# Alternating the two layers' products within a unit of an expert feed-forward, and ScalarE's parts in natural order

## The chip, the cores and the metric

The kernel runs on one core of one Trainium2 chip. The metric is the device time of one execution in microseconds; before the change the median of three runs is 390.2 us (389.4 to 390.35). A core has five engines that run side by side, each with its own queue of instructions: TensorE (PE, matrix products, with the weight loads PEld), VectorE (DVE), ScalarE (ACT), GpSimd (POOL) and SyncE (SP, which issues DMAs). They wait for one another by semaphores alone.

## The reference, cut to what matters

2048 tokens of 128 features pass an n-gram embedding with an encoder, an attention with a Taylor feature map, and then the feed-forward of eight experts, which the change touches. Each expert keeps the 1024 tokens of largest router probability:

```
logits = x_flat @ Wr;  probs = softmax(logits, axis=0)
vals, idx = top_k(probs.T, 1024)
h = gelu(einsum('ecd,edf->ecf', x_flat[idx], W1) + b1[:, None, :])
out_e = einsum('ecf,efd->ecd', h, W2) + b2[:, None, :]
output = zeros.at[idx].add(vals[..., None] * out_e)
```

W1 is 128 x 512 and W2 512 x 128 for each expert; all is float32.

## The kernel before

The embedding and the attention run over eight sequences of 256 tokens (186 us). Then comes the feed-forward. The kernel gathers no tokens: it computes every expert for all 2048 tokens and multiplies each result by a weight that is zero where the expert did not choose the token. The weights come from a threshold that VectorE looks for meanwhile.

**Units.** The work is cut into 16 units: unit u is expert u // 2 on one half of the tokens (1024). In a unit the 512 hidden features are four parts f of 128. A float32 product is three products of split operands (high x high, low x high, high x low; lines L1190 to L1192 in `products`), on two halves of 512 tokens, so six matmuls for each of these:

- H(u,f) is `hidden(u, f)`: layer 1 for part f, from x_hi and x_lo, into one of two pairs of PSUM banks in turn. It waits for the Gelu two parts before (`hid_ready`), which frees its banks.
- O(u,f) is `output(u, f)`: layer 2 for part f, from hid_hi and hid_lo, summed over the four parts into `ps_out`, of which there is one. It waits for `low_ready`, and for f = 0 also for `o_taken`: the sum of unit u-1 has been read.

ScalarE does, for each part, the Gelu G(u,f) (`gelu`, L609, PSUM to `hid`, three slots) and the copy C(u,f) (`high_hidden`, L617, `hid` rounded into `hid_hi`). VectorE does L(u,f) (`low_hidden`, L878, `hid_lo` = `hid` - `hid_hi`). So a part passes H, G, C, L, O.

**The sum of a unit.** In units 0 to 7 the token weights aren't known, and ScalarE moves the sum into `arena`: `hold(u)` (L623), after O(u,3). In units 8 to 15 VectorE reads it and multiplies it by the weights: `weigh_output` (L966, into `part`), `add_part` (L976) adds it to `acc`, and `weigh_held` and `add_held` (L985 or L988, and L996) do the same for what was held.

**Beside it.** In units 1 to 5 VectorE looks for the threshold, two digits a unit: `count_candidates` (L917, seven compares), a small matmul on TensorE (`sum_counts`, L1307), `take_digit` (L924 to L930). In unit 6 `token_weights` ends the search, and SP sends the weights through DRAM into `w_bc`. In every even unit but the last ScalarE rounds an expert's weights (`high_weights`, L553 and L555), and POOL subtracts (`low_weights`, L449 and L451, the "split").

**What sets the order.** Each engine's order is written out by hand. TensorE's loop over u = 1 to 15 issues H(u,0) O(u-1,2) O(u-1,3) H(u,1) H(u,2) O(u,0) H(u,3) O(u,1), with a small matmul of the search in two places. ScalarE's loop issues G0 C0 hold G1 G2 C1 C2 G3 [weights] C3. VectorE's issues L0 to L3 in order with the search, or from unit 8 on with L0, weigh_output, weigh_held, L1, L2, add_part, L3, add_held.

Of the kernel before, what the change touches and what calls it, by code (L numbers as in the profile page):

```python
# [64 lines left out]
def lm_layer(nc, windows, x_flat, table, gates, byte_emb_t, enc_byte_t, enc_ngram_t, b_enc,  # L65
             wq_t, wk_t, wv_t, wo_t, w_router, w1, b1_t, w2, b2_t, out):
    ctx = ExitStack()
    with ctx:
# [324 lines left out]
        def _(pool):  # L393
# [36 lines left out]
            for group, ((first, end), _) in enumerate(HASH_GROUPS):  # L430
                pool.wait_ge(s["index_ready"], group + 1)
                for a in range(HALVES):
                    for k in range(first, end):
                        nc.gpsimd.indirect_dma_start(  # L434
                            rows[:, 0, a * NG + k, :], None, table,
                            bass.IndirectOffsetOnAxis(ap=index[:, a, k:k + 1], axis=0))\
                            .then_inc(rows_landed[0][a], 16)
# [46 lines left out]
        def _(act):  # L484
# [62 lines left out]
            def high_weights(e):  # L547

                par = e % 2
                act.wait_ge(w_landed[par], 32 * (e // 2 + 1))  # L550
                if e >= 2:
                    act.wait_ge(s["oe_mm"], (e - 1) * PARTS * FT)
                nc.scalar.activation(w1_hi[:, par, :], w1_in[:, par, :], ACT.Copy)\  # L553
                    .then_inc(s["whi_ready"], 1)
                nc.scalar.activation(w2_hi[:, par, :, :], w2_in[:, par, :, :], ACT.Copy)\  # L555
                    .then_inc(s["whi_ready"], 1)
# [45 lines left out]
            def gelu(u, f):  # L602

                g = u * FT + f
                act.wait_ge(s["hid_mm"], g + 1)

                if g >= HID_SLOTS:
                    act.wait_ge(s["low_ready"], g - HID_SLOTS + 1)
                nc.scalar.activation(hid[:, g % HID_SLOTS, :], ps_hid[g % 2], ACT.Gelu,  # L609
                                     bias=b1[:, u // PARTS, f:f + 1]).then_inc(s["hid_ready"], 1)  # L610

            def high_hidden(u, f):
                g = u * FT + f
                act.wait_ge(s["hid_ready"], g + 1)
                if u:
                    act.wait_ge(s["oe_mm"], g - FT + 1)
                nc.scalar.activation(hid_hi[:, f, :], hid[:, g % HID_SLOTS, :], ACT.Copy)\  # L617
                    .then_inc(s["hi_ready"], 1)

            def hold(u):  # L620

                act.wait_ge(s["oe_mm"], (u + 1) * FT)
                nc.scalar.activation(held_at(u), ps_out, ACT.Identity,  # L623
                                     bias=b2[:, u // PARTS:u // PARTS + 1]).then_inc(s["o_taken"], 1)
# [29 lines left out]
            for u in range(1, UNITS):  # L654
                gelu(u, 0)
                high_hidden(u, 0)
                if u <= HELD_UNITS:
                    hold(u - 1)
                gelu(u, 1)
                gelu(u, 2)  # L660
                high_hidden(u, 1)
                high_hidden(u, 2)
                gelu(u, 3)
                if u % PARTS == 0 and u // PARTS + 1 < EXPERTS:
                    high_weights(u // PARTS + 1)
                high_hidden(u, 3)


# [378 lines left out]
        def _(pe):  # L1047
            mm = nc.tensor.matmul

            def half(a):  # L1050
                return slice(a * P, (a + 1) * P)
# [136 lines left out]
            def products(o, wh, wl, xh, xl, first, last):  # L1188

                mm(o, wh, xh, start=first, stop=False)  # L1190
                mm(o, wl, xh, start=False, stop=False)  # L1191
                return mm(o, wh, xl, start=False, stop=last)  # L1192

            def hidden(u, f):

                e, c = divmod(u, PARTS)
                g = u * FT + f
                if c == 0 and f == 0:
                    pe.wait_ge(s["w_split"], e + 1)
                if u < PARTS and f == 0:  # L1200
                    pe.wait_ge(s["v_ready"], BATCH)
                    pe.wait_ge(s["xlo_ready"], (u + 1) * BATCH // PARTS)
                if g == 1:
                    pe.wait_ge(s["sq_ready"], BATCH * HEADS)
                if g >= 2:
                    pe.wait_ge(s["hid_ready"], g - 1)
                for a in range(2):
                    t = slice(c * UNIT + a * CHUNK, c * UNIT + (a + 1) * CHUNK)
                    ins = products(ps_hid[g % 2][:, a * CHUNK:(a + 1) * CHUNK],
                                   w1_hi[:, e % 2, half(f)], w1_lo[:, e % 2, half(f)],  # L1210
                                   x_hi[:, t], x_lo[:, t], True, True)
                ins.then_inc(s["hid_mm"], 1)

            def output(u, f):

                e = u // PARTS
                pe.wait_ge(s["low_ready"], u * FT + f + 1)
                if u and f == 0:
                    pe.wait_ge(s["o_taken"], u)
                for a in range(2):  # L1220
                    t = slice(a * CHUNK, (a + 1) * CHUNK)
                    ins = products(ps_out[:, t], w2_hi[:, e % 2, f, :], w2_lo[:, e % 2, f, :],
                                   hid_hi[:, f, t], hid_lo[:, f, t], f == 0, f == FT - 1)
                    if u == UNITS - 1 and f == FT - 1:
                        ins.then_inc(s["last_half"], 1)
                if not (u == UNITS - 1 and f == FT - 1):
                    ins.then_inc(s["oe_mm"], 1)
# [72 lines left out]
            def total():  # L1300
                pe.wait_ge(s["exp_ready"], 1)
                pe.wait_ge(s["neg_m_ready"], 1)
                mm(ps_total, same[:], esum[:], start=True, stop=True).then_inc(s["total_mm"], 1)

            def sum_counts(n):
                pe.wait_ge(s["cnt_ready"], n + 1)
                mm(ps_cnt, same_bf[:], cnt[:], start=True, stop=True).then_inc(s["cnt_mm"], 1)  # L1307

            def sum_ties():
                pe.wait_ge(s["ties"], 1)  # L1310
                mm(ps_above, same_bf[:], tie_cnt[:, 0:1], start=True, stop=True)
                mm(ps_ahead, earlier_bf[:], tie_cnt[:, 1:2], start=True, stop=True).then_inc(s["ties_mm"], 1)
# [19 lines left out]
            for u in range(1, UNITS):  # L1332
                step = 2 * (u - FIRST_SEARCH)
                hidden(u, 0)
                output(u - 1, 2)
                if u == 1:
                    total()
                elif u <= TIES_UNIT:
                    sum_counts(step - 1)
                output(u - 1, 3)  # L1340
                hidden(u, 1)
                hidden(u, 2)
                if u < TIES_UNIT:
                    sum_counts(step)
                elif u == TIES_UNIT:
                    sum_ties()
                output(u, 0)
                hidden(u, 3)
                output(u, 1)
# [77 lines left out]
```

## Time and profile before

| | |
|---|---|
| median of three runs | 390.2 us |
| the profiled execution's own time | 388.56 us |
| its span, first to last instruction | 386.6 us |
| TensorE busy | 319.0 us (83% of the span) |
| VectorE busy | 250.4 us (65%) |
| ScalarE busy | 232.4 us (60%) |
| GpSimd busy | 126.5 us (33%) |
| mean granted TensorE clock | 0.981 |
| units 2 to 15, O(1,1) to O(15,1) | 198.61 to 372.28 us |

Times in the rows are microseconds from the start of the span. A row of the timeline has start, length, engine, line of the kernel, instruction, what it writes and reads, and in brackets how long the engine sat idle before it and what ended that. A matmul's length (0.39) is longer than the interval to the next one (0.23), since matmuls overlap; the time at which TensorE takes up work is read from starts.

### The profile page before, as it was taken

How to read it: one execution, taken by the hardware profiler on the slowest of the kernel's cores; microseconds unless marked ns; L12 is line 12 of the kernel's file. 1: busy time of each engine (PE TensorE's matmuls, PEld its weight loads, DVE VectorE, ACT ScalarE, POOL GpSimd, SP SyncE). 2: the span in 40 equal slices, each digit the busy share in tenths (PEclk: the TensorE clock that was granted, in tenths of full speed). 3: DMA queues.
4: the chain of work that ended last, by engine and by line, in shares of the span. 5: the costliest groups of instructions: out<-in, count | busy, mean ns of one | idle time of the engine just before them, and what ended most of it. 6: DMA issues, size and time to landing. Idle time of an engine off the chain costs nothing.

```text
span 386.6 us, 5498 instructions
## 1 busy us (share of the span) xinstructions
PE 319.0 (83%) x1805; PEld 244.7 (63%) x1805; DVE 250.4 (65%) x654; ACT 232.4 (60%) x346; POOL 126.5 (33%) x152
## 2 busy tenths in 40 slices
PE   1176879979799777877599898999999999999994
PEld 0165657667677655645466666667777767777774
DVE  6903426585566868654477877776445779788783
ACT  1211436556375535775878678678887677766660
POOL 5777777777777850000000302103003030030000
PEclk9999989999899969999999999999999999999999
DMA  5512212112111140000000100200743123300003
GB/s 129 150 48 53 50 50 54 48 50 53 44 53 48 49 109 3 0 2 0 0 2 1 54 3 0 55 2 0 298 199 118 57 97 110 109 0 2 0 1 109
DMA packets 13689, 21.33 MB, mean 55 GB/s; under 512 B 2849, under 2 KB 10018, under 8 KB 12578
## 3 DMA queue, kind: packets, MB, share of 16 engines
q1 hardware_dynamic: 10594, 14.74, 11.6%
q0 software_dynamic: 3072, 6.30, 6.4%
q8 instruction: 12, 0.20, 0.2%
q14 instruction: 11, 0.09, 0.1%
HBM read 19.92 MB, written 1.11 MB: 54 GB/s over the span
## 4 chain that ended last, share of the span: by engine, by line
PE 37%; POOL 20%; issue 16%; DVE 15%; ACT 10%; DMA 1%; POOLq 0%; ACTq 0%; DVEq 0%
POOL arena L424 17%; PE psum L1190 11%; PE psum L1192 9%; PE psum L1191 9%; DVE hid_lo L878 8%; ACT hid_hi L617 5%; POOL arena L434 3%; DVE hits L917 2%; ACT hid L609 2%; DVE arena L798 1%; PE psum L1115 1%; PE psum L1147 1%; PE psum L1069 1%; PE psum L1116 1%; DMA arena<-in_table,index_b 1%
## 5 line engine op out<-in xcount | busy, mean ns | idle before, releaser
L878 DVE TENSOR_TENSOR hid_lo<-hid,hid_hi 128x1024 fp32r<-128x1024 f32 x64 | 82.8, 1314 | 46.2 <-ACT hid_hi L617 46.2
L424 POOL DMA_INDIRECT arena<-in_table,index_b x84 | 81.6, 972 | 29.1 <-issue 23.5
L609 ACT ACTIVATE hid<-psum,b 128x1024 f32<-128x1024 f32 x64 | 71.3, 1115 | 33.1 <-PE psum L1192 30.3
L449 POOL TENSOR_TENSOR w_lo<-w_in,w_hi 128x512 fp32r<-128x512 f32 x8 | 10.9, 1368 | 179.2 <-ACT w_hi L555 179.1
L1190 PE MATMUL psum<-hid_hi,w_hi 128*128 128x512 f32 x128 | 54.3, 424 | 14.6 <-DVE hid_lo L878 13.6
L617 ACT ACTIVATE hid_hi<-hid 128x1024 fp32r<-128x1024 f32 x64 | 65.8, 1054 | 0.8
L1190 PE MATMUL psum<-x_hi,w_hi 128*128 128x512 f32 x128 | 50.4, 394 | 3.1 <-ACT hid L609 3.1
L1191 PE MATMUL psum<-hid_hi,w_lo 128*128 128x512 f32 x128 | 50.2, 392 | 0.0
L1192 PE MATMUL psum<-hid_lo,w_hi 128*128 128x512 f32 x128 | 50.0, 391 | 0.0
L1191 PE MATMUL psum<-x_hi,w_lo 128*128 128x512 f32 x128 | 49.9, 390 | 0.0
L1192 PE MATMUL psum<-x_lo,w_hi 128*128 128x512 f32 x128 | 49.9, 389 | 0.0
L1069 PE MATMUL psum<-arena 128*128 128x128 f32 x192 | 30.8, 322 | 22.4 <-DMA arena<-in_table,index_b 11.9
L1069 PEld LDWEIGHTS psum<-arena 128*128 128x128 f32 x192 | 28.3, 231 | 25.1 <-issue 21.1
L1190 PEld LDWEIGHTS psum<-hid_hi,w_hi 128*128 128x128 f32 x128 | 24.1, 188 | 30.0 <-DVE hid_lo L878 24.6
L1190 PEld LDWEIGHTS psum<-x_hi,w_hi 128*128 128x128 f32 x128 | 24.0, 188 | 8.6 <-issue 3.6
L502 ACT ACTIVATE arena<-psum 128x384 f32<-128x384 f32 x64 | 27.7, 486 | 1.8 <-PE psum L1130 0.8
L494 ACT ACTIVATE mean_t<-psum 128x128 f32<-128x128 f32 x16 | 4.4, 277 | 40.4 <-PE psum L1069 40.4
L1192 PEld LDWEIGHTS psum<-hid_lo,w_hi 128*128 128x128 f32 x128 | 24.0, 188 | 5.4
L1192 PEld LDWEIGHTS psum<-x_lo,w_hi 128*128 128x128 f32 x128 | 24.0, 188 | 5.1
L1191 PEld LDWEIGHTS psum<-x_hi,w_lo 128*128 128x128 f32 x128 | 24.0, 188 | 4.9
L525 ACT ACTIVATE hid_hi<-psum 128x512 fp32r<-128x512 f32 x32 | 18.6, 597 | 14.2 <-PE psum L1116 13.8
L1191 PEld LDWEIGHTS psum<-hid_hi,w_lo 128*128 128x128 f32 x128 | 24.1, 188 | 3.5
(171 smaller groups left out, 514.0 us busy)
## 6 DMA issues: line engine op xcount, KB each, us to landing
w_bc<-weights_scratch SPq DMA_DIRECT2D x8, 1024.0 KB, 5.5
w_in<-in_w SPq DMA_DIRECT2D x16, 256.0 KB, 3.1
arena<-in_table,index_b POOLq DMA_INDIRECT x84, 2.5
out<-w_bc SPq DMA_DIRECT2D x4, 256.0 KB, 2.3
w_bc<-in_x_flat SPq DMA_DIRECT2D x1, 512.0 KB, 5.7
arena<-in_table,index POOLq DMA_INDIRECT x12
win_i<-in_windows SPq DMA_DIRECT2D x1, 64.0 KB, 1.8
encb<-in_enc_byte_t SPq DMA_DIRECT2D x1, 64.0 KB
```

Source lines behind the costliest of these rows:

```text
L424: nc.gpsimd.indirect_dma_start(rows[:, par, c, :], None, table, bass.IndirectOffsetOnAxis(ap=index_b[:, par, c:c + 1], axis=0))\
L434: nc.gpsimd.indirect_dma_start(rows[:, 0, a * NG + k, :], None, table, bass.IndirectOffsetOnAxis(ap=index[:, a, k:k + 1], axis=0))\
L449: nc.gpsimd.tensor_tensor(w1_lo[:, par, :], w1_in[:, par, :], w1_hi[:, par, :].bitcast(F32), ALU.subtract)
L502: nc.scalar.activation(probs[:, g, j, :], ps_score(2 * g + j)[:, 0:3 * P], ACT.Square, bias=1.0, scale=0.25).then_inc(s["sq_ready"], 1)
L525: nc.scalar.activation(qk4[:, g, :, :], halves(psum[:, spread_bank(n, g), :]), ACT.Copy)\
L609: nc.scalar.activation(hid[:, g % HID_SLOTS, :], ps_hid[g % 2], ACT.Gelu, bias=b1[:, u // PARTS, f:f + 1]).then_inc(s["hid_ready"], 1)
L617: nc.scalar.activation(hid_hi[:, f, :], hid[:, g % HID_SLOTS, :], ACT.Copy)\
L878: V.tensor_tensor(hid_lo[:, f, :], hid[:, g % HID_SLOTS, :], hid_hi[:, f, :].bitcast(F32), ALU.subtract).then_inc(s["low_ready"], 1)
L1069: ins = mm(ps_sums[a], rows[:, par, a * NG + k, :], gate_diag[:, a, k, :], start=k == 0, stop=k == NG - 1)
L1190: mm(o, wh, xh, start=first, stop=False)
L1191: mm(o, wl, xh, start=False, stop=False)
L1192: return mm(o, wh, xl, start=False, stop=last)
```

## The change

TensorE's loop now alternates the two layers strictly: H(u,0) O(u-1,2) H(u,1) O(u-1,3) H(u,2) O(u,0) H(u,3) O(u,1). ScalarE's loop takes the parts one by one: G0 C0 G1 hold C1 G2 C2 [weights] G3 C3; the hold stands behind the second Gelu, and the rounding of the next weights ahead of the fourth. All instructions are the same, and the orders of the other engines are too.

```
                 gelu(u, 0)
                 high_hidden(u, 0)
+                gelu(u, 1)
                 if u <= HELD_UNITS:
                     hold(u - 1)
-                gelu(u, 1)
+                high_hidden(u, 1)
                 gelu(u, 2)
-                high_hidden(u, 1)
                 high_hidden(u, 2)
-                gelu(u, 3)
                 if u % PARTS == 0 and u // PARTS + 1 < EXPERTS:
                     high_weights(u // PARTS + 1)
+                gelu(u, 3)
                 high_hidden(u, 3)
...
                     sum_counts(step - 1)
+                hidden(u, 1)
                 output(u - 1, 3)
-                hidden(u, 1)
                 hidden(u, 2)
```

TensorE, a unit behind the held ones (unit 10), before: the first of the six matmuls of each product, from H(10,0) to O(10,1). A product that reads x_hi is an H, one that reads hid_hi an O.

```order
L1190 MATMUL psum<-x_hi,w1_hi 128x512 [waits hid_ready]
...
L1190 MATMUL psum<-hid_hi,w2_hi 128x512 [waits low_ready]
...
L1190 MATMUL psum<-hid_hi,w2_hi 128x512 [waits low_ready]
...
L1190 MATMUL psum<-x_hi,w1_hi 128x512 [waits hid_ready]
...
L1190 MATMUL psum<-x_hi,w1_hi 128x512 [waits hid_ready]
...
L1190 MATMUL psum<-hid_hi,w2_hi 128x512 [waits o_taken,low_ready]
...
L1190 MATMUL psum<-x_hi,w1_hi 128x512 [waits hid_ready]
...
L1190 MATMUL psum<-hid_hi,w2_hi 128x512 [waits low_ready]
```

The same eight products now:

```order
L1190 MATMUL psum<-x_hi,w1_hi 128x512 [waits hid_ready]
...
L1190 MATMUL psum<-hid_hi,w2_hi 128x512 [waits low_ready]
...
L1190 MATMUL psum<-x_hi,w1_hi 128x512 [waits hid_ready]
...
L1190 MATMUL psum<-hid_hi,w2_hi 128x512 [waits low_ready]
...
L1190 MATMUL psum<-x_hi,w1_hi 128x512 [waits hid_ready]
...
L1190 MATMUL psum<-hid_hi,w2_hi 128x512 [waits o_taken,low_ready]
...
L1190 MATMUL psum<-x_hi,w1_hi 128x512 [waits hid_ready]
...
L1190 MATMUL psum<-hid_hi,w2_hi 128x512 [waits low_ready]
```

The third and fourth products have changed places: O(9,3) stands behind H(10,1), and between it and O(10,0), which waits for `o_taken`, there is one product where there were two.

ScalarE, unit 8, which has both a hold and weights to round (arena<-psum,b2 is the hold, hid<-psum,b1 a Gelu, hid_hi<-hid a copy), before:

```order
L609 ACTIVATE hid<-psum,b1 128x1024 [waits low_ready,hid_mm]
L617 ACTIVATE hid_hi<-hid 128x1024 [waits oe_mm,hid_ready]
L623 ACTIVATE arena<-psum,b2 128x1024 [waits oe_mm]
L609 ACTIVATE hid<-psum,b1 128x1024 [waits low_ready,hid_mm] x2
L617 ACTIVATE hid_hi<-hid 128x1024 [waits oe_mm,hid_ready] x2
L609 ACTIVATE hid<-psum,b1 128x1024 [waits low_ready,hid_mm]
L553 ACTIVATE w1_hi<-w1_in 128x512 [waits oe_mm,w_landed1]
L555 ACTIVATE w2_hi<-w2_in 128x512
L617 ACTIVATE hid_hi<-hid 128x1024 [waits oe_mm,hid_ready]
```

And now:

```order
L609 ACTIVATE hid<-psum,b1 128x1024 [waits low_ready,hid_mm]
L617 ACTIVATE hid_hi<-hid 128x1024 [waits oe_mm,hid_ready]
L609 ACTIVATE hid<-psum,b1 128x1024 [waits low_ready,hid_mm]
L623 ACTIVATE arena<-psum,b2 128x1024 [waits oe_mm]
L617 ACTIVATE hid_hi<-hid 128x1024 [waits oe_mm,hid_ready]
L609 ACTIVATE hid<-psum,b1 128x1024 [waits low_ready,hid_mm]
L617 ACTIVATE hid_hi<-hid 128x1024 [waits oe_mm,hid_ready]
L553 ACTIVATE w1_hi<-w1_in 128x512 [waits oe_mm,w_landed1]
L555 ACTIVATE w2_hi<-w2_in 128x512
L609 ACTIVATE hid<-psum,b1 128x1024 [waits low_ready,hid_mm]
L617 ACTIVATE hid_hi<-hid 128x1024 [waits oe_mm,hid_ready]
```

The second copy no longer stands behind the third Gelu, the hold is behind the second Gelu, and the two weight copies are one instruction pair earlier, ahead of the fourth Gelu.

## Rows read from the trace of the kernel before

**Rows 1.** The page: the span, and busy time of each engine.

```profile
span 386.6 us, 5498 instructions
...
PE 319.0 (83%) x1805; PEld 244.7 (63%) x1805; DVE 250.4 (65%) x654; ACT 232.4 (60%) x346; POOL 126.5 (33%) x152
```

**Rows 2.** Windows: stretch, length, busy PE PEld DVE ACT POOL, clock, DMA share, GB/s.

```profile
198.60:211.10 12.50, 11.78 (x51) 8.74 (x51) 9.62 (x44) 9.51 (x10) 0.00 (x0) 1.00 0.00 1
211.10:225.30 14.20, 11.95 (x51) 8.81 (x51) 11.65 (x44) 10.40 (x12) 3.54 (x2) 1.00 0.13 37
...
300.20:312.10 11.90, 11.21 (x49) 8.97 (x49) 8.22 (x8) 8.41 (x9) 0.00 (x0) 1.00 0.28 102
```

**Rows 3.** TensorE's waits, 186 to 387 us: total, times, longest.

```profile
PE psum L1190 <- DVE hid_lo L878: 13.6, 20, 1.5
```

**Rows 4.** Timeline of TensorE around three O(u,1): u = 1, 14, 15.

```profile
198.61 0.50 PE L1190 MATMUL psum<-hid_hi,w_hi 128*128 128x512 f32 x1 [0.64 <-DVE hid_lo L878]
...
360.41 0.50 PE L1190 MATMUL psum<-hid_hi,w_hi 128*128 128x512 f32 x1 [0.69 <-DVE hid_lo L878]
...
370.97 0.39 PE L1191 MATMUL psum<-x_hi,w_lo 128*128 128x512 f32 x1
371.20 0.39 PE L1192 MATMUL psum<-x_lo,w_hi 128*128 128x512 f32 x1
372.28 0.50 PE L1190 MATMUL psum<-hid_hi,w_hi 128*128 128x512 f32 x1 [0.69 <-DVE hid_lo L878]
372.62 0.40 PE L1191 MATMUL psum<-hid_hi,w_lo 128*128 128x512 f32 x1
```

**Rows 5.** Timeline of ScalarE and VectorE in unit 15, from G(15,2).

```profile
368.90 1.12 ACT L609 ACTIVATE hid<-psum,b 128x1024 f32<-128x1024 f32 x1 [0.24 <-PE psum L1192]
...
369.92 1.99 ACT L617 ACTIVATE hid_hi<-hid 128x1024 fp32r<-128x1024 f32 x2
...
371.00 2.36 DVE L878 TENSOR_TENSOR hid_lo<-hid,hid_hi 128x1024 fp32r<-128x1024 f32 x2 [1.73 <-ACT hid_hi L617]
...
371.81 1.11 ACT L609 ACTIVATE hid<-psum,b 128x1024 f32<-128x1024 f32 x1
...
372.95 1.06 ACT L617 ACTIVATE hid_hi<-hid 128x1024 fp32r<-128x1024 f32 x1
```

**Rows 6.** Timeline: last matmul of O(3,3) and its hold; G(0,2) and H(1,0).

```profile
231.17 0.39 PE L1192 MATMUL psum<-hid_lo,w_hi 128*128 128x512 f32 x1
...
231.60 1.12 ACT L623 ACTIVATE arena<-psum,b 128x1024 f32<-128x1024 f32 x1 [1.00 <-PE psum L1192]
...
184.74 2.12 ACT L609 ACTIVATE hid<-psum,b 128x1024 f32<-128x1024 f32 x2
...
186.00 0.47 PE L1190 MATMUL psum<-x_hi,w_hi 128*128 128x512 f32 x1 [3.06 <-ACT hid L609]
```

**Rows 7.** Timeline: weigh_output of unit 10 and O(11,0), which waits for it.

```profile
319.81 1.27 DVE L966 SCALAR_TENSOR_TENSOR part<-psum,b,w_bc 128x1024 f32<-128x1024 f32 x1
...
321.23 0.47 PE L1190 MATMUL psum<-hid_hi,w_hi 128*128 128x512 f32 x1 [0.26 <-DVE part L966]
```

**Rows 8.** Timeline of VectorE and POOL at unit 2's split.

```profile
212.64 0.34 DVE L917 TENSOR_SCALAR_CACHE_REDUCE hits<-key,cand 128x128 bf16<-128x128 f32 x1
...
212.90 4.50 DVE L878 TENSOR_TENSOR hid_lo<-hid,hid_hi 128x1024 fp32r<-128x1024 f32 x2
...
212.78 1.30 POOL L449 TENSOR_TENSOR w_lo<-w_in,w_hi 128x512 fp32r<-128x512 f32 x1 [71.92 <-ACT w_hi L555]
214.03 2.29 POOL L451 TENSOR_TENSOR w_lo<-w_in,w_hi 128x512 fp32r<-128x512 f32 x1
```

**Rows 9.** Timeline of VectorE: a digit (203.43), its counts (from 204.03), L(2,0).

```profile
203.43 0.17 DVE L924 TENSOR_SCALAR_CACHE_REDUCE hit<-psum 128x7 f32<-128x7 f32 x1 [0.65 <-PE psum L1307]
...
204.03 0.17 DVE L913 TENSOR_TENSOR base<-marks,cand 128x8 int32<-128x8 int32 x1
...
205.98 1.22 DVE L878 TENSOR_TENSOR hid_lo<-hid,hid_hi 128x1024 fp32r<-128x1024 f32 x1
```

More of the change, by code:

```diff
@@ L656, in _ @@
                 high_hidden(u, 0)
+                gelu(u, 1)
                 if u <= HELD_UNITS:
                     hold(u - 1)
-                gelu(u, 1)
+                high_hidden(u, 1)
                 gelu(u, 2)
-                high_hidden(u, 1)
                 high_hidden(u, 2)
-                gelu(u, 3)
                 if u % PARTS == 0 and u // PARTS + 1 < EXPERTS:
                     high_weights(u // PARTS + 1)
+                gelu(u, 3)
                 high_hidden(u, 3)
@@ L1339, in _ @@
                     sum_counts(step - 1)
+                hidden(u, 1)
                 output(u - 1, 3)
-                hidden(u, 1)
                 hidden(u, 2)
```

## The prediction

> **What bounds the kernel now.** The page comes first: TensorE is the busiest engine, 83% of a span of 386.6 us [rows 1], so the question is where it stands still. The windows, one for each unit, come next. A unit is eight products; in the 14.20 us from 211.10 to 225.30 TensorE is busy 11.95, in the 11.90 us from 300.20 it is busy 11.21, and its granted clock is 1.00 in both, the upper of its two levels, 2.4 GHz [rows 2]. Then the list of TensorE's waits from 186 us on: 20 waits of 13.6 us in total are for `hid_lo` of VectorE [rows 3]. The timeline says where they lie: nearly always ahead of O(u,1), the last product of a unit [rows 4]. The reader is to see that the wait belongs to the order: VectorE and ScalarE have idle time in the same windows.
>
> The cost of that order is read from slots. From 360.41 to the end of the last matmul of H(15,3) (371.20 + 0.23) are eight products and one restart: 11.02 us. A restart is an interval of 0.34 us (372.28 to 372.62) in place of 0.23 (370.97 to 371.20), so 0.11. Hence a product is (11.02 - 0.11) / 8 = 1.364 us, called S, and a unit without a stall 10.91 us. O(15,1) begins at 372.28 where 371.43 was possible: 0.85 late, plus 0.11 [rows 4]. O(1,1) begins at 198.61, O(15,1) at 372.28: 14 units in 173.67 us, where 14 x 10.91 = 152.7 would do: 20.9 us lost. O(1,1) itself stands with a recorded idle of 0.64, by the same reading about 0.9. Together 21.8 us. I set 0.45 of it aside, an allowance, for the search's small matmuls between the products, which stay.
>
> Why O(u,1) is late: ScalarE takes both Gelus before the first copy. G(15,2) starts at 368.90, C(15,1) at 369.92, L(15,1) at 371.00, O(15,1) at 372.28 [rows 5]: steps of 1.02, 1.08 and 1.28. So L(u,1) hangs on H(u,2), and only O(u,0) and H(u,3) lie between.
>
> **The change, part by part.** No instruction is added or removed; the orders of VectorE, POOL and SP stay. No moved step issues a DMA; the loads of the token weights, which SP starts behind unit 6's split on POOL, and their first user in unit 8 move forward together. I lay out one unit anew, with t = 0 at the end of H(u,1)'s slot. TensorE then has O(u-1,3) at 0, H(u,2) at 1.36, O(u,0) at 2.73, H(u,3) at 4.09, O(u,1) at 5.46, H(u+1,0) at 6.82, O(u,2) at 8.18, H(u+1,1) at 9.55. Steps from rows: end of a slot to ScalarE 0.20 (231.17 + 0.23, then 231.60); ScalarE's start to a released product 1.26 (184.74 to 186.00) [rows 6]; Gelu to its own copy 1.14, to another instruction 1.02, copy to the next 0.95 (two in 1.89) [rows 5].
>
> *O(u,1).* With a hold: G1 at 0.20, hold at 1.36 + 0.20 = 1.56, C1 at 2.58, L1 at 3.66, O(u,1) possible at 4.94. It is due at 5.46, so 0.5 is spare and the old stall goes. Without a hold C1 is earlier, and VectorE's queue counts: weigh_output from 1.56, one vector step of about 1.15 (two L take 2.36) behind it, L1 at about 3.9, ready at 5.2. Still in time. Unit 6 is the exception: its token weights, five chained vector steps, stand ahead of L1 and wait for the ties after H(u,2). The digit's three steps take 0.60 [rows 9]; for five and the way from TensorE I take up to 1.8, so L1 starts by 4.5 and O(6,1) by 5.8 against 5.46 + 0.17: with the restart 0.3 stays.
>
> *O(u,0), the new wait.* Its accumulator is free when hold or weigh_output has read O(u-1,3). Two hidden products lay between before, now one, H(u,2). Hold: 1.56 + 1.26 = 2.82 against 2.73, so 0.09 late, or 0.05 behind a count matmul; with the restart 0.17. Eight units: 1.4 us. weigh_output: its start to the released product took 1.42 (319.81 to 321.23) [rows 7], so 1.56 + 1.42 = 2.98, 0.25 late, with the restart 0.36. Seven units (9 to 15): 2.5 us. In units 11 and 13 it is later, since POOL's split in the unit before takes turns with VectorE (below): L2 to 6.3, POOL to 7.5, add_part to 8.7, POOL to 9.8, L3 to 11.0, add_held to 12.1, the next L0 to 13.3, where weigh_output would otherwise begin at 1.56 + 10.91 + 0.36 = 12.8. I add 0.4 each, 0.8. Behind this wait stand H(u,3) and all later products; ScalarE and VectorE wait with them.
>
> *High weights ahead of G(u,3).* Two copies push G3, C3 and L3 by about 1 us (an estimate: each has half the columns of a 0.95 copy); O(u,3) is due after H(u+1,1) at 10.91 and L3 then starts at about 8.9, ready at 10.2: no wait by itself. But POOL's two split instructions now start about t = 6.8 instead of beside the late copies. In the trace two L that take 2.36 us together elsewhere [rows 5] take 4.50 beside them, and POOL's second one takes 2.29 [rows 8]: the two engines take turns, instruction by instruction. In units 2 and 4 the search fills VectorE as well: digit 0.60, counts 1.95 (203.43, 204.03, 205.98) [rows 9]. L1 at 3.66, counts at 4.8, L2 at 6.75; POOL comes at nearly the same moment. If L2 is first: L2 to 7.9, POOL to 9.1, L3 to 10.25, digit and counts to 12.8, next L0 ready at 14.1 against 2.73 + 10.91 = 13.64: 0.3 beyond the hold's wait, in units 3 and 5: 0.6. If POOL is first, everything moves by one POOL turn and the wait for O(u,2) comes too: about 1.5 more for each of the two. The trace can't tell a tie, so both ends stand, 0 and 3.0, and I take the middle, 1.5.
>
> The Trainium skill, SBUF — State Buffer, section SBUF: two separate sides, says that the port pair which VectorE and GpSimd share is an exclusive lock held for a whole instruction, for a vector instruction with two SBUF inputs against a GpSimd instruction that reads SBUF. The turns of [rows 8] agree. By that rule the counts, with one SBUF input, need not yield: POOL's row at 212.78 begins inside the count of 212.64 and is 1.30 long, so nothing speaks against it. If the counts took part too, POOL would have to wait for them and L2 would always win its turn: 374.8 in place of the forecast below.
>
> *ScalarE's pairs.* G and its own copy side by side cost 1.14 instead of 1.02, three times a unit: 0.36 us. ScalarE is busy 8.41 of 11.90 us in a late unit and 9.5 of 12.50 in an early one [rows 2], so it hides; without that idle time it would cost 0.36 x 15 = 5.4.
>
> *The end.* After O(15,1) no hidden products follow. L(15,3) starts at about 8.3 in the unit's time and O(15,3) can start at 9.5, where TensorE is free at about 9.0: 0.4 more than before. What follows it is untouched.
>
> **Sum.** New: 1.4 + 2.5 + 0.8 + 0.6 + 1.5 + 0.3 + 0.4 = 7.5, and 0.45 that stays: 7.95. Saved: 21.8 - 7.95 = 13.9 us. The profiled execution took 388.56 us (span 386.6 and 2.0 around it): 374.7. The median of the three runs, 390.2, is 1.6 above the profiled one; I forecast that median: 376.3.
>
> **Rivals.**
> (a) POOL takes its turn first in units 2 and 4 and the vector chain also slips in unit 6 or the late split units: the whole 3.0 and another 2 of the kind. For: the tie above. Against: L2 is a hair earlier by my times. 376.3 + 1.5 + 2 = 379.8.
> (b) The early units gain only the O(u,1) stall, 0.95 each, since VectorE with the search (9.62 busy of 12.50 [rows 2]) sets their pace: units 2 to 6, three of about 12.5 us and two of 14.2 before, become 11.55 and 13.25, together 61.2. My forecast for them is 5 x (10.91 + 0.17) + 0.4 + 0.6 + 0.3 + 1.5 = 58.2, so this gives 376.3 + 3 = 379.3. For: VectorE's share there. Against: by the times above L2 and L0 have spare time in all units without a split.
> (c) Slower: the round trip at O(u,0) is not the bare 1.46 or 1.62 us but finds its engine in the middle of another instruction, a Gelu (1.14) or a vector step (1.15), in every unit. Then O(u,0) costs 0.17 + 1.14 in eight units and 0.36 + 1.15 in seven: 21.1; with 0.6 + 0.3 + 0.4 + 0.45 that is 22.8 against 21.8 saved: 1.0 us more, and with POOL's turns 2.5: 392.7. The two sides are even at a delay of about 1.0 us a unit. For: 321.23 shows such a wait for `part` in the old order. Against: L0 runs from about -0.3 to 0.9, so VectorE is free at 1.56, and G1 has left ScalarE by 1.22.
> (d) The stall only moves: gain nothing, 390.2. It needs 1.45 us of new wait in every unit; only (c)'s place could supply it.
>
> **How the numbers follow.** Forecast 0.66, (a) 0.15, (b) 0.10, (c) 0.04, (d) 0.02; 0.03 for a better case than forecast, no turn lost and no wait for the hold: 376.3 - 1.5 - 1.4 - 0.6 = 372.8. Range 372.8 to 381.5: the forecast with its bounds, (a), and (b) together with the 2 us that (a) adds elsewhere (381.3). Below 0.3% (1.2 us) a measurement of this kernel can't be told from no change; faster 0.94, same 0.02, slower 0.04.
>
> **What would show it.** After: no wait ahead of O(u,1) but in unit 6; short waits ahead of O(u,0), released by `arena` L623 up to unit 8 (0.1 or less) and by `part` L966 from unit 9 (about 0.25); units of 11.2 us early and 11.3 late, 11.7 after a split; TensorE busy in the window of a late unit nearly all of it, clock still 1.00. Wrong would be: waits for `hid_lo` ahead of O(u,2) in units 3 and 5 of more than 1 us (a), early units above 12 us (b), waits for `part` or `arena` above 1 us (c), or a clock under 1.00 in these windows.

## The result and the profile after

| | before | after |
|---|---|---|
| median (4 runs each) | 390.1 us | 374.57 us (373.43 to 376.54) |
| profiled execution, own time | 388.56 us | 374.34 us |
| its span | 386.6 us | 372.6 us |
| O(1,1) to O(15,1) | 198.61 to 372.28: 173.67 us | 198.99 to 357.97: 158.98 us |
| O(15,3) to the end of the span | 10.91 us | 10.90 us |

The ratio of after to before is 0.961, with a 95% interval of 0.957 to 0.965. The forecast was 376.3 us, in a range of 372.8 to 381.5.

The page of the kernel after, against [rows 1]: TensorE is busy about as long, in a span 14 us shorter.

```profile
span 372.6 us, 5498 instructions
...
PE 316.3 (85%) x1805; PEld 247.3 (66%) x1805; DVE 250.0 (67%) x654; ACT 235.4 (63%) x346; POOL 125.9 (34%) x152
```

Windows of the kernel after, one unit each, against [rows 2] (columns as there). The first and the last unit are filled, at clock 1.00; the middle one, in which GpSimd works, still has 0.57 us without work.

```profile
199.00:210.20 11.20, 11.20 (x51) 8.95 (x50) 9.66 (x43) 9.57 (x11) 0.00 (x0) 1.00 0.00 1
210.20:222.20 12.00, 11.43 (x52) 9.01 (x51) 10.94 (x47) 10.51 (x12) 4.58 (x2) 1.00 0.14 45
290.00:301.30 11.30, 11.19 (x50) 8.96 (x50) 8.41 (x8) 9.41 (x10) 0.00 (x0) 1.00 0.35 132
```

TensorE's waits of the kernel after from 186 us on (total, times, longest):

```profile
PE psum L1190 <- DVE hid_lo L878: 1.8, 4, 0.6
...
PE psum L1190 <- DVE part L966: 0.7, 2, 0.4
```

The 20 waits of 13.6 us for `hid_lo` [rows 3] are 4 of 1.8 us. The two for `part` were there before, with 0.5 us, ahead of the same two products, O(11,0) and O(13,0):

```profile
PE psum L1190 <- DVE part L966: 0.5, 2, 0.3
```

Of the 20, only 15 stood ahead of O(u,1), with 8.8 of the 13.6 us. The others stood ahead of O(0,2) and, in units 3 and 5, of O(u-1,2) and O(u-1,3); before, in unit 3:

```profile
215.22 0.50 PE L1190 MATMUL psum<-hid_hi,w_hi 128*128 128x512 f32 x1 [1.06 <-DVE hid_lo L878]
...
217.45 0.50 PE L1190 MATMUL psum<-hid_hi,w_hi 128*128 128x512 f32 x1 [0.55 <-DVE hid_lo L878]
```

The list holds only an idle that the trace marks. The rest is read from starts. "Late" below is the time from where a product could have begun (0.23 us after the start of the last matmul ahead of it) to where it did. The timeline of the kernel after, TensorE ahead of O(2,0) and O(10,0):

```profile
207.06 0.39 PE L1192 MATMUL psum<-x_lo,w_hi 128*128 128x512 f32 x1
207.29 0.18 PE L1307 MATMUL psum<-cnt,same_bf 128*128 128x7 bf16 x1
207.39 0.47 PE L1190 MATMUL psum<-hid_hi,w_hi 128*128 128x512 f32 x1
...
297.97 0.39 PE L1192 MATMUL psum<-x_lo,w_hi 128*128 128x512 f32 x1
298.47 0.47 PE L1190 MATMUL psum<-hid_hi,w_hi 128*128 128x512 f32 x1
```

O(2,0) follows the count matmul at once and is 0.10 late; the hold that it waits for starts at 206.13 and by the step of 1.26 [rows 6] would release it at the same 207.39, so the two causes can't be told apart there. O(10,0) is 298.47 - 297.97 - 0.23 = 0.27 late. No O(u,1) is late any more; before, it was 0.65 to 0.86 late in every unit but 11 and 13, where it was 0.3, as [rows 4] show it for two. The four waits that are left for `hid_lo` are those of O(0,2), the second product of the loop, O(3,0), O(5,0) and O(15,3).

Read the same way through all units: a unit takes 11.24 us in units 2, 4 and 6, 11.92 and 11.90 in 3 and 5, 11.16 and 11.10 in 7 and 8, 11.23 to 11.28 in the plain late ones (9, 10, 12, 14 and 15), 11.52 and 11.44 in 11 and 13. Their sum is 158.98.

### The profile page after: what moved, and what is told of

Same layout as the page of the kernel before. It is cut to its first block, busy times and chain, and to the rows that moved or that the text cites. A ratio compares the mean times of both kernels' runs of the same rounds, so it can differ in the third digit from the quotient of the medians.

```text
span 372.6 us, 5498 instructions
## 1 busy us (share of the span) xinstructions
PE 316.3 (85%) x1805; PEld 247.3 (66%) x1805; DVE 250.0 (67%) x654; ACT 235.4 (63%) x346; POOL 125.9 (34%) x152
## 4 chain that ended last, share of the span: by engine, by line
PE 40%; POOL 21%; issue 15%; DVE 15%; ACT 7%; DMA 1%; POOLq 0%; DVEq 0%; ACTq 0%
POOL arena L424 17%; PE psum L1190 11%; PE psum L1192 10%; PE psum L1191 10%; DVE hid_lo L878 4%; POOL arena L434 3%; ACT hid L609 3%; DVE hits L917 2%; ACT hid_hi L617 2%; DVE arena L798 1%; DVE acc L976 1%; PE psum L1115 1%; PE psum L1147 1%; DVE part L966 1%; PE psum L1069 1%
## 5 line engine op out<-in xcount | busy, mean ns | idle before, releaser
L878 DVE TENSOR_TENSOR hid_lo<-hid,hid_hi 128x1024 fp32r<-128x1024 f32 x64 | 81.2, 1272 | 30.5 <-ACT hid_hi L617 30.1
L617 ACT ACTIVATE hid_hi<-hid 128x1024 fp32r<-128x1024 f32 x64 | 67.7, 1059 | 1.7
L449 POOL TENSOR_TENSOR w_lo<-w_in,w_hi 128x512 fp32r<-128x512 f32 x8 | 12.4, 1550 | 165.9 <-ACT w_hi L555 165.8
L1190 PE MATMUL psum<-hid_hi,w_hi 128*128 128x512 f32 x128 | 52.1, 407 | 3.0 <-DVE hid_lo L878 1.8
L1190 PE MATMUL psum<-x_hi,w_hi 128*128 128x512 f32 x128 | 51.4, 402 | 3.1 <-ACT hid L609 3.1
L1069 PEld LDWEIGHTS psum<-arena 128*128 128x128 f32 x192 | 28.0, 229 | 26.3 <-issue 20.9
```

What stands on the lines that cost most here:

```text
L449: nc.gpsimd.tensor_tensor(w1_lo[:, par, :], w1_in[:, par, :], w1_hi[:, par, :].bitcast(F32), ALU.subtract)
L878: V.tensor_tensor(hid_lo[:, f, :], hid[:, g % HID_SLOTS, :], hid_hi[:, f, :].bitcast(F32), ALU.subtract).then_inc(s["low_ready"], 1)
L1069: ins = mm(ps_sums[a], rows[:, par, a * NG + k, :], gate_diag[:, a, k, :], start=k == 0, stop=k == NG - 1)
```

## The experiments

Each experiment was compared with the kernel before on the same chip. Beside the median stands the stretch O(1,1) to O(15,1) of the profiled execution, the *stage* (before 173.67, after 158.98), which is free of the scatter of the 186 us ahead of it: in the profiled executions of these kernels H(1,0) begins anywhere from 185.4 to 188.8 us. Among the kernels from "the changed kernel again" on the intervals of the ratios overlap, so what tells them apart is the stage (158.98 and 159.05 in two executions of the changed kernel) and the waits, each read from one execution.

| kernel | median us | ratio to before, 95% | stage us |
|---|---|---|---|
| TensorE's order alone | 392.71 | 1.007 (1.004 to 1.011) | 175.69 |
| ScalarE's order alone | 387.64 | 0.992 (0.988 to 0.997) | 169.28 |
| hold ahead of G(u,1) | 380.34 | 0.977 (0.970 to 0.983) | 164.16 |
| C(u,1) behind G(u,2) | 384.96 | 0.988 (0.984 to 0.993) | 169.58 |
| the changed kernel again | 374.53 | 0.959 (0.953 to 0.966) | 159.05 |
| weights behind G(u,3) again | 376.62 | 0.964 (0.958 to 0.969) | 161.08 |
| weigh_held first | 377.53 | 0.964 (0.957 to 0.970) | 162.88 |
| GpSimd behind the digit | 373.17 | 0.960 (0.955 to 0.965) | 157.70 |
| weigh_output in halves | 372.77 | 0.956 (0.950 to 0.962) | 157.18 |
| and odd rounding | 371.93 | 0.955 (0.949 to 0.961) | 156.88 |
| and weigh_held behind L(u,1) | 371.32 | 0.952 (0.946 to 0.959) | 156.33 |
| the mix of all | 372.08 | 0.955 (0.951 to 0.960) | 155.47 |

### Each order alone

One half of the change each: the new order of TensorE with the old one of ScalarE, and the reverse (the diff is the one shown for the change, cut in two).

> Theory (one timetable for both engines): TensorE's new order alone gains nothing. With ScalarE's old order hold starts 1.56 us after H(u,1)'s slot, G1 2.6, G2 3.6, C1 4.6, L1 5.7, so O(u,1) can start at 7.0 where it is due at 5.46: the stall ahead of O(u,1) grows to about 1.3 to 1.5 us in units 1 to 8 and stays at about 0.5 in units 9 to 15, and the new wait ahead of O(u,0) comes on top. About 2.7 us slower than before: 392.8. Rival (the two edits bring their shares separately, TensorE's order being the main one): most of the 15.5 us is here, 382 or less.

> ScalarE's new order under TensorE's old one. Theory: in units 1 to 8 hold now stands behind G1 and so behind H(u,1), which in TensorE's old order leaves one product fewer between hold and O(u,0): a wait of about 1.05 us ahead of O(u,0), released by arena, in place of the stall ahead of O(u,1). Units 9 to 15 have neither and run at 11.0 us, but the units after a split lose about 2 us ahead of O(u-1,3), where TensorE asks for L3 one product earlier. Together about 2.8 us faster than before: 387.3. Rival (shares add up): what the other kernel of this pair leaves of 15.5 us, so 382 or less if TensorE's order alone brings under half.

Measured: 392.71 and 387.64, where the two together give 374.57. The stage changes by +2.0 and -4.4 alone, and by -14.7 together. The stage of ScalarE's order alone shows more than the whole kernel gains, since it leaves out unit 1, which is 0.26 longer there, and O(15,1) to O(15,3), which takes 0.60 more. Waits of TensorE, TensorE's order alone:

```profile
PE psum L1190 <- DVE hid_lo L878: 14.4, 16, 1.5
```

ScalarE's order alone, the waits and then the timeline of ScalarE and TensorE around O(2,0):

```profile
PE psum L1190 <- DVE hid_lo L878: 7.9, 9, 2.0
PE psum L1190 <- ACT arena L623: 7.4, 8, 0.9
```

```profile
207.13 1.12 ACT L609 ACTIVATE hid<-psum,b 128x1024 f32<-128x1024 f32 x1 [2.00 <-PE psum L1192]
208.14 1.10 ACT L623 ACTIVATE arena<-psum,b 128x1024 f32<-128x1024 f32 x1
...
209.39 0.47 PE L1190 MATMUL psum<-hid_hi,w_hi 128*128 128x512 f32 x1 [0.92 <-ACT arena L623]
```

With TensorE's order alone O(u,1) is later than before in units 1 to 8 (1.21 to 1.37): the hold now waits for a later O(u-1,3), and both Gelus and the copy stand behind it (in unit 2 the hold starts at 206.31 after 2.40 of idle, the Gelus at 207.32, the copies at 209.32, O(2,1) at 211.77). With ScalarE's alone that wait is gone, but O(u,0) is 1.10 late in the same units: the hold, behind G1, starts at 208.14, when the sum that it reads has long been complete, because H(u,1) and so G1 come after O(u-1,3) in the old order. TensorE's order alone lengthens the stall at O(u,1), ScalarE's alone moves it to O(u,0); neither gains more than a third of what both do. In units 3 and 5, which took 14.2 before, TensorE's order alone leaves 14.14, ScalarE's alone 12.84 and 12.81. In units 10, 12, 14 and 15, which have no hold, ScalarE's order alone reaches 10.93 to 10.96 us a unit, less than the 11.23 of the full change: there two products still lie between O(u-1,3) and O(u,0). It pays behind a split: O(10,3) and O(12,3) are 2.1 late, and units 11 and 13 take 13.1. No run joins that order of the late units with the new one of the early units.

### Where the hold and the copy stand

Both start from the changed kernel, with one line moved in ScalarE's loop.

```
                 high_hidden(u, 0)
-                gelu(u, 1)
                 if u <= HELD_UNITS:
                     hold(u - 1)
+                gelu(u, 1)
                 high_hidden(u, 1)
```

> The changed kernel with the hold put back ahead of the second Gelu. Theory: the hold, waiting for O(u-1,3), delays G1, C1 and L1 by one instruction: O(u,1) possible at 6.1 against 5.6, so a stall of about 0.4 us ahead of O(u,1) and 0.2 ahead of O(u,2) in units 1 to 8, none in 9 to 15; units 3 and 5 lose about 0.3 more. About 4.7 us slower than the changed kernel: 379.3. Rival: ScalarE idles anyway in the unit, so the hold's place costs nothing: 374.6.

```
                     hold(u - 1)
-                high_hidden(u, 1)
                 gelu(u, 2)
+                high_hidden(u, 1)
                 high_hidden(u, 2)
```

> The changed kernel with the second copy put back behind the third Gelu (G0 C0 G1 hold G2 C1 C2 weights G3 C3). Theory: L(u,1) hangs on H(u,2) again: G2 at 2.93, C1 3.95, L1 5.0, O(u,1) at 6.3 where it is due at 5.6: 0.5 to 0.7 us late in every unit, with the restart. About 9 us slower than the changed kernel: 383.8. Rival: it is TensorE's alternation that took the stall away, the copies' order is free: 374.6 to 376.

Measured: 380.34 and 384.96, 5.8 and 10.4 us above the changed kernel; in the stage 5.2 and 10.6. With the hold first, O(u,1) is 0.42 to 0.50 late in most units to 8. With C1 behind G2, it is 0.58 to 0.72 late in units 1 to 8 and 0.45 to 0.48 in the plain late ones. The wait list of each (hold first, then copy behind) shows the same releaser:

```profile
PE psum L1190 <- DVE hid_lo L878: 3.8, 10, 0.7
```

```profile
PE psum L1190 <- DVE hid_lo L878: 7.0, 14, 1.5
```

Both came out within 1.2 us of what the timetable gave: the chain G1, C1, L1 is what O(u,1) hung on, as the prediction said.

### The changed kernel again, and the round trip at O(u,0)

> The changed kernel once more, on the chip of the next kernels: 374.6, ratio to before 0.961.

It gave 374.53, and a stage of 159.05. Next, the late wait was cut: VectorE reads the unit's sum in two halves, and the first half releases the first three matmuls of O(u,0).

```
-                    weigh_output(u - 1).then_inc(s["o_taken"], 1)
+                    weigh_output(u - 1, slice(0, CHUNK)).then_inc(s["o_half"], 1)
+                    weigh_output(u - 1, slice(CHUNK, UNIT)).then_inc(s["o_taken"], 1)
...
-                if u and f == 0:
+                late = u > HELD_UNITS and f == 0
+                if late:
+                    pe.wait_ge(s["o_half"], u - HELD_UNITS)
+                elif u and f == 0:
                     pe.wait_ge(s["o_taken"], u)
                 for a in range(2):
+                    if late and a:
+                        pe.wait_ge(s["o_taken"], u)
```

> The changed kernel with weigh_output of units 8 to 14 in two halves of 512 columns, each releasing the two halves of O(u,0) by itself. Theory (the wait ahead of O(u,0) in units 9 to 15 is the round trip 1.56 + 1.42 against 2.73): the first half can start 0.6 us earlier and the second is not late, so the wait of 0.27 us and its restart go in seven units; VectorE pays some 0.15 a unit, which shows where POOL's split has put it behind (units 11 and 13). About 1.8 us faster than the changed kernel: 372.8. Rival: the freed time turns up as a stall at O(u,1), since VectorE is the next bound: 374.6.

Measured 372.77, stage 157.18: 1.8 us gained in both. VectorE's two halves, and O(9,0), whose last matmul ahead began at 286.21:

```profile
285.28 1.41 DVE L966 SCALAR_TENSOR_TENSOR part<-psum,b,w_bc 128x512 f32<-128x512 f32 x2 [0.37 <-PE psum L1193]
...
286.44 0.39 PE L1191 MATMUL psum<-hid_hi,w_hi 128*128 128x512 f32 x1
```

O(9,0) begins 0.23 after the matmul ahead, so without any delay; units 9, 10 and 15 take 10.89, 10.90 and 10.93, and 12 and 14 11.01 and 11.02. The late wait was the time that VectorE needs to read the sum. The reverse, `weigh_held` moved ahead of `weigh_output`, makes the read later:

```
                 low_hidden(u, 0)
+                weigh_held(u - HELD_UNITS)
                 if u > HELD_UNITS:
...
-                weigh_held(u - HELD_UNITS)
                 low_hidden(u, 1)
```

> The changed kernel with weigh_held ahead of weigh_output in VectorE's queue in units 9 to 15. It measures the price of a late eviction, the place of the prediction's slower rival. Theory: weigh_output then starts about 0.5 us later, the wait ahead of O(u,0) grows from 0.27 to about 0.75 in those seven units, and more after a split: about 3.7 us slower than the changed kernel, 378.3. Rival: the wait is not the round trip's, so the queue ahead of it costs nothing: 374.6.

Measured 377.53; the stage is 3.9 us longer. The wait list has `part` ahead of all seven late O(u,0):

```profile
PE psum L1190 <- DVE part L966: 5.0, 7, 1.0
```

So the mechanism of rival (c) exists, at 0.4 to 0.7 us more a unit; in the changed kernel nothing stands ahead of that read but in units 11 and 13, where L(u,0) itself is behind (below).

### The weights' place, and GpSimd's turns

```
                 high_hidden(u, 2)
+                gelu(u, 3)
                 if u % PARTS == 0 and u // PARTS + 1 < EXPERTS:
                     high_weights(u // PARTS + 1)
-                gelu(u, 3)
```

> The changed kernel with the rounding of the next weights put back behind the fourth Gelu. Theory: POOL's split starts about 1 us later and meets L3, the digit and the counts of units 2 and 4 at a later point of the same chain: the waits ahead of O(3,0) and O(5,0) grow; G3 is earlier but no one waits for it. About 1.9 us slower than the changed kernel: 376.5. Rival: the rounding's place was only to spare G3 a delay that nobody waits for: 374.6 or a little less.

Measured 376.62, and 2.1 us in the stage, 0.85 in each of units 11 and 13 and 0.2 in each of 3 and 5. The total came out near the expected 1.9, but that was luck: the theory had it in units 3 and 5, and most of it lies in 11 and 13. So with the old place the gain would be smaller; rounding ahead of G3 is the better of the two.

What remains in units 3 and 5 was the open point. VectorE and GpSimd of the kernel after, in unit 2, against [rows 8]:

```profile
211.39 1.22 DVE L878 TENSOR_TENSOR hid_lo<-hid,hid_hi 128x1024 fp32r<-128x1024 f32 x1
213.46 1.38 DVE L878 TENSOR_TENSOR hid_lo<-hid,hid_hi 128x1024 fp32r<-128x1024 f32 x1 [0.86 <-ACT hid_hi L617]
...
215.15 0.87 DVE L930 TENSOR_TENSOR cand<-base,digit_at 128x8 int32<-128x8 int32 x1
...
218.00 1.22 DVE L878 TENSOR_TENSOR hid_lo<-hid,hid_hi 128x1024 fp32r<-128x1024 f32 x1
...
219.53 0.17 DVE L930 TENSOR_TENSOR cand<-base,digit_at 128x8 int32<-128x8 int32 x1
```

```profile
211.41 2.35 POOL L449 TENSOR_TENSOR w_lo<-w_in,w_hi 128x512 fp32r<-128x512 f32 x1 [70.54 <-ACT w_hi L555]
213.72 2.27 POOL L451 TENSOR_TENSOR w_lo<-w_in,w_hi 128x512 fp32r<-128x512 f32 x1
```

And TensorE there:

```profile
219.28 0.50 PE L1190 MATMUL psum<-hid_hi,w_hi 128*128 128x512 f32 x1 [0.57 <-DVE hid_lo L878]
```

L(2,2) is first by 0.02 us, and GpSimd's L449 waits for it. L(2,3), at 213.46, takes 1.38 in place of 1.22. GpSimd's second instruction waits for L(2,3) and then runs to 215.99; the digit's third step, 128 x 8 elements, starts meanwhile and takes 0.87 in place of 0.17. The counts, L(3,0) and O(3,0), 0.75 late, follow from there. The test keeps that second instruction until the digit is taken, so that it runs beside the counts:

```
                 nc.gpsimd.tensor_tensor(w1_lo[:, par, :], w1_in[:, par, :],
                                         w1_hi[:, par, :].bitcast(F32), ALU.subtract)
+                if e in (2, 3):
+                    pool.wait_ge(s["base_ready"], 4 * e - 3)
...
-                                ALU.bitwise_or)
+                                ALU.bitwise_or).then_inc(s["base_ready"], 1)
```

> The changed kernel, but GpSimd's second subtraction of units 2 and 4 (L451) waits until VectorE has taken the unit's second digit, so that it runs beside the counts, which have one SBUF input. Theory (GpSimd's turn holds the digit's third step, 0.87 us in place of 0.17, and with it the counts, the next L(u,0) and O(u,0) of units 3 and 5): the third step falls back to 0.17, the digit and the counts end 0.7 earlier, O(3,0) and O(5,0) are 0.1 late in place of 0.75, their units 11.25 in place of 11.9, O(1,1) to O(15,1) 157.7 in place of 159.0, the median 373.3. Rival (the vector queue of these units is too long by itself, or the counts also give way to GpSimd): the third step is short, but the counts are longer than 1.95 us by as much, O(3,0) stays 0.7 late and the median is 374.6.

Timeline of that kernel (its lines are 2 further on), the digit's third step on VectorE, the first and the last of seven counts, GpSimd's second instruction between them, then L(3,0) and O(3,0):

```profile
215.97 0.17 DVE L932 TENSOR_TENSOR cand<-base,digit_at 128x8 int32<-128x8 int32 x1
...
216.26 0.34 DVE L919 TENSOR_SCALAR_CACHE_REDUCE hits<-key,cand 128x128 bf16<-128x128 f32 x1
...
216.42 1.30 POOL L453 TENSOR_TENSOR w_lo<-w_in,w_hi 128x512 fp32r<-128x512 f32 x1 [1.84 <-DVE base L915]
...
217.86 0.34 DVE L919 TENSOR_SCALAR_CACHE_REDUCE hits<-key,cand 128x128 bf16<-128x128 f32 x1
...
218.12 1.22 DVE L880 TENSOR_TENSOR hid_lo<-hid,hid_hi 128x1024 fp32r<-128x1024 f32 x1
...
219.46 0.47 PE L1192 MATMUL psum<-hid_hi,w_hi 128*128 128x512 f32 x1
```

The digit's step takes 0.17, GpSimd 1.30 beside the counts, which start every 0.27 us with and without it. O(3,0) is 0.11 late, units 3 and 5 take 11.24 and 11.25, and the stage is 157.70. That settles it: the digit's turn was all that units 3 and 5 paid. The median, 373.17, lies on the side of the theory, but 1.3 us is inside its interval; the stage carries the verdict.

### Towards a faster version

From the kernel with halves, the next weights were rounded in odd units, behind the first Gelu, and then `weigh_held` was put behind L(u,1).

```
                 gelu(u, 0)
+                if u % PARTS == 1 and u > 1 and u // PARTS + 1 < EXPERTS:
+                    high_weights(u // PARTS + 1)
                 high_hidden(u, 0)
```

> As the kernel with halves, and the next expert's weights are rounded one unit later, in odd units behind G0. Theory: POOL's split then falls on other vector instructions, not on the chain L3, digit, counts, L0 of units 3 and 5 nor ahead of weigh_output in units 11 and 13: the waits of 0.75 (twice) and 0.5 (twice) shrink to about half. About 3.1 us faster than the changed kernel: 371.5. Rival: two POOL turns cost VectorE the same wherever they fall, and the weights come later: 372.8 or slower.

```
-                weigh_held(u - HELD_UNITS)
                 low_hidden(u, 1)
+                weigh_held(u - HELD_UNITS)
```

> As the kernel before it, and weigh_held behind L1 in units 8 to 15. Theory: with the sum read earlier L1 is the next instruction that TensorE asks for, by 0.18 us in units 9, 11 and 13, and weigh_held has no one waiting: 0.9 us faster than the kernel before it, 370.6. Rival: no wait of that kind is left in VectorE's queue: 371.5.

They gave 371.93 and 371.32. Both gained less than expected: 0.30 and 0.55 in the stage, where 1.3 and 0.9 were. Of the first, units 3 and 5 still take 11.69 and 11.68, since GpSimd now meets L(u,0) there (L(3,0) takes 1.92), units 11 and 13 gain 0.13 each, and units 9 and 10 lose 0.29 and 0.12. The second gained in units 10, 12 and 14, which now take 10.88, and hardly in 9, 11 and 13 (11.16), where the theory had it: O(u,0) is 0.17 late there as before. The last kernel joins what helped: odd rounding from unit 7 on only, and GpSimd's wait for the digit in units 2 and 4.

> The changed kernel with the three edits that helped apart: weigh_output in two halves, weigh_held behind L(u,1), the weights of experts 4 to 7 rounded in odd units behind the first Gelu; those of experts 2 and 3 stay in units 2 and 4, with GpSimd's second subtraction behind the digit. If the gains add: units 3 and 5 11.25 (11.7 with all rounding in odd units), O(1,1) to O(15,1) 155.5 in place of 156.3, median 370.5. If the digit's wait was not what units 3 and 5 paid for: 11.7 to 11.9 there, 371.3 or more.

Units 3 and 5 take 11.23 and 11.24, and the stage of 155.47 is the shortest. The median, 372.08, is not: its kernel before had 389.37 on that chip, that of the other runs 390.73, and the ratios overlap. So the four last kernels all beat the changed one in the stage, by 1.8 to 3.5 us, and the medians can't rank them; the lowest measured is 371.32.

## Why the prediction was right, and where it missed

The bound was read rightly: TensorE's idle time belonged to the two orders and not to the engines' speed. The stage lost 20.9 us over 14 x 10.91 before and loses 6.24 now. The stall at O(u,1), 0.85 and a restart of 0.11, would be 13.4 of the 20.9 if all 14 units had it whole. Another 6.4 stood in units 2 to 6 beside it, 2.3 each in 3 and 5; that these go too was what the prediction's timetable gave and what rival (b) doubted. By the prediction's terms, inside that stretch:

| term | predicted | measured |
|---|---|---|
| hold units (u = 2 to 8) with the small matmuls | 7 x 0.17 + 0.45 = 1.64 | 5 x 0.33 + 0.25 + 0.19 = 2.09 |
| late units (9 to 15) | 7 x 0.36 = 2.52 | 7 x 0.333 = 2.33 |
| more in units 3 and 5 | 0.6 + 1.5 = 2.1 | 0.68 + 0.66 = 1.34 |
| more in units 11 and 13 | 0.8 | 0.48 |
| unit 6 | 0.3 | 0 |
| sum | 7.36 | 6.24 |

- *O(u,1)*: the wait went in all units. Unit 6, the exception of the prediction, had none either: the token weights and the way from TensorE took 1.60 (the ties' first matmul at 253.59, L1 at 255.19), where the prediction put 1.8 as an upper end into its sum.
- *O(u,0)*: as predicted in place and cause; O(u,0) is 0.10 late behind a hold, in units 7 and 8 by the hold itself (predicted 0.09), and 0.27 behind `weigh_output` (predicted 0.25). The halves and the reverse show that it is VectorE's read. The term as a whole was too small, 1.64 against 2.09: units 7 and 8, without small matmuls, are 0.25 and 0.19 over 10.91 where 0.17 was taken, and search units 0.33 where 0.17 and 0.09 of the allowance were.
- *High weights ahead of G(u,3)*: **this step failed** in its size and in its cause. The prediction saw a tie between L2 and GpSimd and took 1.5, the middle of 0 and 3.0; L2 won it, so that 1.5 was nothing. It set 0.6 beside it for a vector queue that would be 0.3 too long in each unit; with GpSimd kept out of the digit's way the units take 11.24, so that was nothing either. What they paid was not in the sum: the digit's third step lost 0.70 to GpSimd's second instruction, while the prediction's chain has one turn of GpSimd, ahead of L3, and none for that instruction behind it. That 1.34 was paid where 2.1 was set down is luck. In units 11 and 13 the chain of turns was sized at 0.8 and is 0.48. Its turns came in the order forecast: in unit 10 add_part and L3 each take 2.3 us with GpSimd's instructions (from 301.73 and 302.99) in between, and weigh_output in unit 11 starts at 308.53. That is 0.26 behind its start a unit earlier plus an undisturbed unit (297.04 + 11.23), where 0.4 was taken.

```profile
297.04 1.28 DVE L966 SCALAR_TENSOR_TENSOR part<-psum,b,w_bc 128x1024 f32<-128x1024 f32 x1 [0.54 <-PE psum L1192]
...
301.79 2.32 DVE L976 TENSOR_TENSOR acc<-acc,part 128x1024 f32<-128x1024 f32 x1
304.03 2.31 DVE L878 TENSOR_TENSOR hid_lo<-hid,hid_hi 128x1024 fp32r<-128x1024 f32 x1
```

- *The turns*: the digit's third step, with two SBUF inputs, ended only with GpSimd's instruction (0.87 against 0.17), however few its elements, and the counts, with one, ran beside GpSimd's 1.30 undisturbed. The Trainium skill, SBUF — State Buffer, section SBUF: two separate sides, has VectorE with two SBUF inputs and a GpSimd instruction that reads SBUF exclude each other for a whole instruction. The trace agrees. The prediction used this for the counts and for the large subtractions and not for the digit's step. It gives 374.8 if the counts took turns as well; the measured 374.57 is near that, but not for that reason, since they take none.
- *The end*: O(15,3) is 1.00 late, 0.56 before: 0.44 more, predicted 0.4.

```profile
361.70 0.50 PE L1190 MATMUL psum<-hid_hi,w_hi 128*128 128x512 f32 x1 [0.40 <-DVE hid_lo L878]
```

- *The total*: profiled to profiled the change is 388.56 - 374.34 = 14.2 us, predicted 13.9. That is closer than the sum deserves. The part ahead of H(1,0) ran 1.0 longer in this execution (H(1,0) begins at 187.01, before at 186.00). Behind it the gain is 15.0: 0.63 in unit 1, 14.69 in the stage, less 0.32 from O(15,1) to O(15,3). In the stage's terms the prediction set 0.45 too little for the hold units and 1.57 too much for the rest. The forecast was 1.7 above the median, of which 1.6 is the distance of before's median from its profiled run, carried over; the profiled run of after is 0.2 below its own.

Against the rivals: no wait for `hid_lo` stands ahead of O(u,2) in units 1 to 15, so (a) fell; units 2, 4 and 6 take 11.24, where (b) wanted 11.55; the waits for `part` are 0.4 at most and a hold costs 0.10, so (c) fell; (d) fell with the result.

## What to carry to other kernels

When one engine waits in the same place of every round, write the round down as a timetable of slots and ask which order of each feeding engine makes each input ready in time; a new order on one engine is judged only together with the order on the other, as the two halves here show (+2.0 and -4.4 us alone, -14.7 together). Once a large stall is gone, the next ones are round trips, and a reader that frees a buffer in halves takes much of these away. Where VectorE and GpSimd share a stretch, go through every vector instruction with two SBUF inputs, the tiny ones too, and put GpSimd's work beside those with one.

## What was not expected of the hardware

The clock at which TensorE takes up work after an idle of some 3 us differs between executions. Windows of H(1,0), the loop's first product, whose place the change leaves, of the kernel before and then of the kernel after:

```profile
186.00:189.10 3.10, 1.62 (x6) 1.01 (x6) 1.26 (x2) 3.10 (x4) 0.00 (x0) 1.00 0.00 0
```

```profile
187.00:190.10 3.10, 2.90 (x6) 1.81 (x6) 1.26 (x2) 2.91 (x4) 0.00 (x0) 0.50 0.00 0
```

The idle ahead was 3.06 us in the one [rows 6] and 3.07 in the other; the granted clock was 1.00 in the one, the upper level of 2.4 GHz, and 0.50 in the other, the lower of 1.2 GHz. It cost nothing here: O(0,2), the next product, waits for `hid_lo` and begins 3.12 us after H(1,0) at the one clock and 3.11 at the other. What decides between the two levels no run here shows; the four kernels with halves, in which nothing ahead of H(1,0) differs, had matmuls of 0.63 us there in two profiled executions and of 0.39 to 0.40 in the two others, after the same idle of 3.07.
